# Reordering one core's DMA issues and step tables in a fused attention and FP4 feed-forward layer

### What does this kernel compute?

```python
def attention(x):
    c_kv = x @ W_dkv.T
    q = (x @ W_dq.T @ W_uq.T).reshape(B, T, nh, hs)
    q_lat = jnp.einsum('bqhd,hdl->bhql', q, k_eff)
    attn = jnp.einsum('bhql,bkl->bhqk', q_lat, c_kv) / sqrt(hs)
    attn = jax.nn.softmax(jnp.where(causal[None, None], attn, -jnp.inf), axis=-1)
    y_lat = jnp.einsum('bhqk,bkl->bhql', attn, c_kv)
    return jnp.einsum('bhql,hld->bqhd', y_lat, v_eff).reshape(B, T, C)

def ffn(x):                      # fp4_linear quantises x and the weight in blocks of 16
    h = jax.nn.silu(fp4_linear(x, w_gate)) * fp4_linear(x, w_up)     # 352 wide
    return fp4_linear(h, w_down)

x = layernorm(x + attention(x))
x = layernorm(x + ffn(x))
```

### What was edited?

Two things are changed, and no instruction is added or removed.

SyncE's order: `max_rows_in(b, 2)` now stands ahead of `operands_in(b + 1, 0)` instead of behind it; and the store of the second chunk of batch b - 1 moves from the end of body b to the start of body b + 1, behind the load of `xp` and the last quad's operands.

The tables: about 90 of their numbers move, most by 1 to 3 steps. A few lines stand for them.

```diff
     NEXT = {
-        "xt": [9, 11], "k": [14, 15], "krest": [18, 20], "q": [21, 21], "v": [19, 25],
+        "xt": [7, 9], "k": [14, 15], "krest": [18, 21], "q": [21, 21], "v": [19, 25],
     }
     LAST = {
-        "x1t": [1, 30], "down": [45, 45, 66, 66],
+        "x1t": [1, 29], "down": [45, 45, 65, 65],
     }
...
-        "xdiv": [69, 13], "xexp": [69, 15], "xmagic": [70, 15], "xround": [70, 17],
+        "xdiv": [69, 12], "xexp": [70, 14], "xmagic": [70, 14], "xround": [70, 18],
...
-        "zstat0": [53, 67], "zstat1": [58, 69], "zmean": [60, 69], "zrstd": [60, 69], "znorm": [62, 71],
+        "zstat0": [49, 67], "zstat1": [56, 70], "zmean": [60, 70], "zrstd": [60, 71], "znorm": [62, 71],
...
     TAIL_LAST = {
-        "x1t": [63, 63, 79, 79], "down": [86, 86, 101, 101],
+        "x1t": [60, 63, 79, 82], "down": [85, 87, 98, 104],
     }
...
-        "zstat0": [86, 86, 101, 101], "zmean": [88, 88, 111, 111], "zrstd": [88, 88, 111, 111], "znorm": [90, 91, 111, 111],
+        "zstat0": [86, 87, 103, 105], "zmean": [86, 87, 113, 116], "zrstd": [88, 88, 113, 116], "znorm": [90, 90, 113, 116],
...
                 if b > 0:
                     operands_in(b, QUADS - 1)
+                if b > 1:
+                    sp.wait_ge(fin_p.sem, fin_p.at(b - 2, 1))
+                    sp.dma_start(out[b - 2, CHUNK:T].rearrange("(n p) c -> p n c", p=P), z[:, 1, :, :]).then_inc(stored[1].sem, 16)
...
                 if b + 1 < B:
                     for a in range(QUADS):
                         scratch_out(b + 1, a)
-                    operands_in(b + 1, 0)
                 max_rows_in(b, 2)
                 if b + 1 < B:
+                    operands_in(b + 1, 0)
                     operands_in(b + 1, 1)
...
                     residual_in(b + 1, 0)
                     max_rows_in(b + 1, 0)
-                if b > 0:
-                    sp.wait_ge(fin_p.sem, fin_p.at(b - 1, 1))
-                    sp.dma_start(out[b - 1, CHUNK:T].rearrange("(n p) c -> p n c", p=P), z[:, 1, :, :]).then_inc(stored[1].sem, 16)
```

More of the change, by code:

```diff
@@ L145, in build @@
     FFN = {
-        "gate": [4, 8, 17, 24, 30, 36, 41, 48], "up": [6, 14, 22, 27, 32, 37, 42, 50], "clamp": [4, 8, 18, 27, 32, 36, 44, 49],
-        "ln": [5, 13, 21, 27, 32, 38, 44, 49], "sig": [6, 14, 22, 28, 33, 39, 45, 49], "h": [6, 14, 24, 31, 33, 39, 48, 50],
-        "amax": [10, 15, 24, 31, 35, 41, 49, 52], "hwide": [10, 17, 25, 32, 39, 41, 49, 52], "hinv": [10, 17, 25, 32, 39, 41, 49, 52],
-        "hdiv": [10, 18, 25, 32, 40, 41, 49, 52], "hexp": [11, 21, 26, 34, 43, 43, 50, 54], "hmagic": [12, 21, 27, 36, 44, 44, 51, 55],
@@ L150, in build @@
-        "hround": [13, 21, 27, 36, 44, 45, 52, 55], "ht": [16, 26, 31, 40, 47, 49, 58, 62],
+        "gate": [4, 8, 17, 24, 30, 35, 41, 48], "up": [6, 14, 22, 27, 32, 36, 42, 50], "clamp": [4, 8, 17, 27, 32, 35, 44, 49],
+        "ln": [6, 14, 22, 28, 32, 37, 45, 50], "sig": [6, 14, 22, 28, 33, 38, 45, 50], "h": [6, 14, 23, 30, 33, 38, 48, 52],
+        "amax": [10, 15, 24, 31, 34, 42, 48, 52], "hwide": [10, 15, 24, 31, 37, 42, 48, 52], "hinv": [10, 17, 25, 32, 39, 42, 49, 53],
+        "hdiv": [10, 17, 25, 32, 39, 42, 49, 53], "hexp": [11, 21, 26, 33, 40, 44, 50, 54], "hmagic": [12, 21, 27, 36, 42, 44, 51, 55],
@@ L160, in build @@
[L160 removed]
+        "lnstat0": [66, 3], "lnstat1": [65, 4], "lnmean": [66, 6], "lnrstd": [66, 6], "lnnorm": [69, 8], "xamax": [69, 11], "xinv": [69, 12],
+        "xdiv": [69, 12], "xexp": [70, 14], "xmagic": [70, 14], "xround": [70, 18],
     }
     NORM2 = {
[L163 removed]
+        "zstat0": [49, 67], "zstat1": [56, 70], "zmean": [60, 70], "zrstd": [60, 71], "znorm": [62, 71],
@@ L164, in build @@
     }
     TAIL_FFN = {
-        "gate": [64, 66, 69, 74, 81, 81, 85, 87], "up": [65, 70, 73, 76, 83, 83, 85, 89], "clamp": [64, 68, 72, 74, 81, 81, 85, 87],
-        "ln": [64, 70, 72, 76, 81, 83, 85, 87], "sig": [65, 70, 72, 76, 81, 83, 85, 87], "h": [66, 70, 73, 76, 83, 84, 90, 90],
-        "amax": [67, 70, 74, 76, 83, 84, 90, 92], "hwide": [67, 72, 74, 76, 83, 85, 90, 92], "hinv": [67, 72, 74, 77, 83, 86, 90, 92],
-        "hdiv": [67, 72, 74, 77, 83, 86, 90, 92], "hexp": [67, 72, 74, 77, 83, 86, 90, 92], "hmagic": [68, 72, 74, 77, 85, 88, 91, 92],
@@ L170, in build @@
-        "hround": [70, 73, 74, 77, 86, 89, 97, 97], "ht": [73, 75, 78, 79, 90, 96, 100, 100],
+        "gate": [64, 66, 69, 70, 83, 83, 87, 89], "up": [66, 70, 73, 77, 85, 85, 87, 93], "clamp": [64, 66, 70, 72, 83, 83, 87, 91],
+        "ln": [65, 68, 72, 75, 83, 86, 88, 91], "sig": [65, 69, 72, 75, 83, 86, 88, 93], "h": [66, 70, 73, 78, 85, 86, 92, 94],
+        "amax": [66, 70, 74, 78, 85, 86, 93, 94], "hwide": [66, 71, 74, 78, 85, 86, 93, 95], "hinv": [67, 71, 74, 78, 85, 87, 93, 95],
+        "hdiv": [67, 71, 74, 78, 85, 87, 93, 95], "hexp": [67, 73, 75, 78, 85, 87, 93, 97], "hmagic": [68, 74, 75, 78, 86, 88, 93, 97],
@@ L171, in build @@
+        "hround": [68, 76, 77, 78, 88, 89, 97, 97], "ht": [74, 78, 78, 79, 89, 94, 98, 98],
     }
     TAIL_LAST = {
-        "x1t": [63, 63, 79, 79], "down": [86, 86, 101, 101],
+        "x1t": [60, 63, 79, 82], "down": [85, 87, 98, 104],
     }
@@ L176, in build @@
         "lnstat0": [52, 54, 76, 76], "lnmean": [54, 54, 76, 76], "lnrstd": [54, 54, 76, 76], "lnnorm": [54, 54, 78, 78], "xamax": [54, 54, 79, 79],
-        "xinv": [54, 54, 79, 79], "xdiv": [54, 54, 79, 79], "xexp": [54, 54, 79, 79], "xmagic": [54, 54, 79, 79], "xround": [56, 56, 79, 79],
+        "xinv": [54, 54, 81, 81], "xdiv": [56, 57, 81, 81], "xexp": [57, 60, 81, 81], "xmagic": [57, 60, 81, 81], "xround": [57, 63, 81, 81],
     }
     TAIL_NORM2 = {
-        "zstat0": [86, 86, 101, 101], "zmean": [88, 88, 111, 111], "zrstd": [88, 88, 111, 111], "znorm": [90, 91, 111, 111],
+        "zstat0": [86, 87, 103, 105], "zmean": [86, 87, 113, 116], "zrstd": [88, 88, 113, 116], "znorm": [90, 90, 113, 116],
     }
```

2 lines of the change are left out of this document (1 added, 1 removed).

### What does the profiler show before the change?

One profiled execution on the slowest core, in us unless ns is written; L12 is line 12 of the kernel. 1 busy time (PEld: TensorE's weight loads), 2 busy tenths in 40 slices (PEclk: granted clock), 3 DMA queues, 4 the chain that ended last, 5 costly groups with the idle time before them and its releaser, 6 DMA issues.

```text
span 675.3 us, 15248 instructions
## 1 busy us (share of the span) xinstructions
PE 538.9 (80%) x5866; PEld 248.4 (37%) x5866; DVE 508.4 (75%) x867; ACT 437.4 (65%) x663; POOL 334.6 (50%) x518
## 2 busy tenths in 40 slices
PE   6285989788798899988897998987988888696443
PEld 3132343333243344434343435344434334232323
DVE  1498786688888778788797778797787875728774
ACT  3311776577687778786687878775678878755320
POOL 5620122110456865655676756656567547618352
PEclk9655999999999999999899999999799999978666
DMA  3498007702120293020320760020300000000000
GB/s 83 105 219 177 1 4 162 168 3 57 50 55 19 51 208 74 1 58 17 85 54 1 168 150 15 19 56 19 74 17 5 1 2 4 0 17 17 0 10 23
DMA packets 33625, 37.98 MB, mean 56 GB/s; under 512 B 5344, under 2 KB 19616, under 8 KB 33552
## 3 DMA queue, kind: packets, MB, share of 16 engines
q1 hardware_dynamic: 33552, 37.00, 23.3%
HBM read 19.64 MB, written 16.78 MB: 54 GB/s over the span
## 4 chain that ended last, share of the span: by engine, by line
PE 42%; DVE 25%; issue 10%; POOL 10%; ACT 8%; DMA 3%; SPq 2%; POOLq 0%; DVEq 0%; ACTq 0%
PE yt_ps L703 13%; DVE top L996 13%; PE ring L665 6%; PE ring L682 6%; PE misc L617 3%; PE misc L635 3%; ACT probs L856 2%; PE ring L649 2%; DMA q_op<-top_t 2%; PE misc L587 2%; PE misc L602 2%; POOL h L1481 1%; PE misc L591 1%; DVE gu L1091 1%; DVE x_amax L1068 1%
## 5 line engine op out<-in xcount | busy, mean ns | idle before, releaser
L996 DVE TENSOR_REDUCE top<-ring 128x2 f32<-128x1024 f32 (+1 forms) x320 | 312.2, 1004 | 74.5 <-PE ring L649 37.7
L856 ACT ACTIVATE probs<-ring 128x1024 f32<-128x1024 f32 x288 | 291.8, 1025 | 66.9 <-PE ring L649 37.7
L703 PE MATMUL yt_ps<-probs,v_op 128*32 128x512 f32 (+3 forms) x1536 | 160.8, 507 | 1.7 <-ACT probs L856 1.6
L665 PE MATMUL ring<-k_op,q_op 56*128 56x512 f16 (+3 forms) x768 | 125.2, 348 | 33.8 <-DMA q_op<-scratch_q 13.5
L682 PE MATMUL ring<-q_op,k_op 59*128 59x512 bf16 (+3 forms) x768 | 120.8, 337 | 29.3 <-DVE top L996 17.5
L665 PEld LDWEIGHTS ring<-k_op,q_op 56*128 56x128 bf16 x768 | 37.9, 95 | 150.2 <-issue 95.0
L682 PEld LDWEIGHTS ring<-q_op,k_op 59*128 59x128 f16 x768 | 37.3, 94 | 95.5 <-issue 47.7
L1470 POOL TENSOR_TENSOR r<-r,yq 128x128 f32<-128x128 f32 x32 | 15.0, 468 | 97.6 <-DVE yq L1038 97.6
L649 PE MATMUL ring<-ident,mask_s 64*128 64x64 bf16 x1024 | 58.2, 196 | 0.0
L649 PEld LDWEIGHTS ring<-ident,mask_s 64*128 64x128 bf16 x1024 | 46.6, 100 | 17.6 <-issue 3.1
L649 PEld LDWEIGHTS ring<-ident,mask_t 64*128 64x128 bf16 x1024 | 45.5, 97 | 15.8 <-issue 2.6
(11 more groups left out here) (197 smaller groups left out, 766.3 us busy)
## 6 DMA issues: line engine op xcount, KB each, us to landing
q_op<-scratch_q SPq DMA_DIRECT2D x30, 224.0 KB
k_op<-scratch_k SPq DMA_DIRECT2D x30, 224.0 KB
scratch_k<-k_part SPq DMA_DIRECT2D x32, 192.0 KB, 3.3
scratch_q<-q_part SPq DMA_DIRECT2D x32, 128.0 KB, 3.0
scratch_q<-q_part SPq DMA_DIRECT2D x16, 192.0 KB, 3.3
xp<-in_L_attn_x_dram SPq DMA_DIRECT2D x4, 512.0 KB, 5.3
r<-in_L_attn_x_dram SPq DMA_DIRECT2D x8, 256.0 KB, 2.9
out_dram<-z SPq DMA_DIRECT2D x6, 256.0 KB, 2.2
```

What stands on the lines that cost most here:

```text
L665: last = nc.tensor.matmul(ring[slot][:, e, at:at + n], q_op[lo:lo + ROWS, pair, i * P:(i + 1) * P], k_op[lo:lo + ROWS, pair, kc * CHUNK:kc ...
L703: last = nc.tensor.matmul(yt_ps[32 * q:32 * (q + 1), lo:CHUNK], v_op[:, j, 4 * a + q, :], probs[:, place[tile] % P_RING, q % 2, at:at + CH ...
L856: nc.scalar.activation(probs[:, n % P_RING, :, :], ring[(2 * n + 1) % 3][:, :, :], ACT.Exp, scale=SCALE).then_inc(t_exp.sem, 1)
L996: last = nc.vector.tensor_reduce(top[:, kc, :, p, i], ring[slot][:, :, at:at + w], AX.X, ALU.max)
```

### How fast was the old version?

| | |
|---|---|
| median of 3 runs | 678.11 us (676.76 to 678.29) |
| profiled execution, its own time | 677.1 us |
| its span in the trace | 675.3 us |
| busy: TensorE / VectorE / ScalarE / GpSimd | 538.9 / 508.4 / 437.4 / 334.6 us |
| mean granted TensorE clock | 0.91 of full |

### What was expected?

No engine was full (TensorE busy 80%, VectorE 75%); waits of one in-order engine for another took the rest. Terms summed to -8.8 us: span 666.5, 668.3 with surroundings, forecast 669.3 us for the median, range 662 to 676.5.

### What happened to the run time?

Change in run time: -1.0%.

The changed kernel takes **671.97 us** (median of 6 runs, 669.66 to 673.47). The kernel before, run beside it, takes 678.25 us (6 runs, 676.76 to 680.47). The ratio is 0.9899, 95% interval 0.9872 to 0.9927: 6.3 us faster, where 8.8 were forecast. The profiled execution took 670.44 us, with a span of 668.6 against 675.3.

What follows compares the result with a forecast made beforehand.

Steps and rivals of the forecast that it cites:

- part a: Step 0.36: rows issued ahead of operand loads end TensorE's 3.17 us idle time before L682; -3.0 us.
- the loaded case: Rows' landing time with other loads in front of them, 5.5 us in the nearest trace rows.
- the unloaded one: Rows' landing time with nothing in front of them, 2.2 us; the estimate was taken near this end.
- Rival 2: Rows land late behind the scratch writes anyway; the tables pay 5.8 us: 672.3 us; chance 0.12.
- Part b: Second chunk's store, moved behind `xp` and the last operands: nothing waited for these; 0, bounds -1 to 0.
- Part c: Steps 14 and 15, bodies 1 and 2: exponent ahead of k shortens ScalarE's 2.14 us wait; -1.0 us.
- Part d: Ends of bodies: maximum ahead of exponent and statistics, against TensorE's 2.23 us wait at step 2.71; -1.0 us.
- Rival 4: Slower: step 70 late in bodies 1 and 2, next starts fall to low clock; about 682.5 us; chance 0.08.
- Part e: Steps 3.60 to 3.66: one `x1t` with its read-out leaves the path where TensorE waits 4.56 us; -1.3 us.
- Part f: Tail's end: earlier `down` operations and tighter tiles, less a second mean and rstd chain; -2.5 us.
- The other moves: About 70 other table numbers within the bodies: work shifted 1 to 3 steps; 0, bounds -4 and +4.
- Rival 1: Only SyncE's order pays, since the tables' gains are taken back by later steps: 675.1 us; chance 0.20.

Runs made afterwards that it cites:

- rows_only: Kernel before with only the rows of unit 2 moved ahead of the next batch's operands: 673.49 us, ratio 0.9948.
- store_only: Kernel before with only the second chunk's store moved behind the last operands: 676.27 us, ratio 0.9992.
- tables_rows: Changed kernel with the second chunk's store put back behind the rows of the next body: 677.31 us, ratio 0.9983.
- sp_only: Kernel before with the whole of SyncE's new order (rows and store moved), old tables: 669.70 us, ratio 0.9905.
- x17_means: Changed kernel with second-chunk rounding back at step 17 and the last two quarters' mean, rstd and normalisation back at 113: 671.52 us, ratio 0.9903.
- rows_2t: Kernel before with the rows of unit 2 moved and two `top_t` buffers, store and tables as before: 670.50 us, ratio 0.9887.
- sp_d: Kernel before with SyncE's whole new order and only the new table numbers for the ends of bodies: 672.46 us, ratio 0.9916.
- tables_only: Kernel before with all of the new tables and SyncE's old order: 682.66 us, ratio 1.0077.

### Why was the prediction right or wrong?

The forecast was 669.3 us, within 662 to 676.5; 671.97 was measured. The sign was right, and so was the largest term, part a. Of the 5.8 us that the tables were to pay, nothing is left, and the 3 us that stand in their place came with the store's move, which was put at nothing. That the total lies as near as it does is luck: two errors took each other back.

**Part a, -3.0: right.** 3.2 us of TensorE's wait are gone, rows_only measured 3.5, and body 0 is 3 us shorter at an equal clock. TensorE asked for the rows 3.46 us after the second one was issued and did not wait, so they landed within that: sooner than the 5.5 us of the loaded case, though no row shows whether they took the 2.2 of the unloaded one. Rival 2, with the rows late behind the scratch writes, is out: TensorE asked for them at 123.64, 4.25 us after the issue began, and they were there. The Trainium skill ("DMA: Bandwidth & Descriptors", Queues, rings and completion order) would have the rows' increment wait for the scratch writes of the same DMA engine, issued up to 119.4 us. It may have, but within those 4.25 us.

**Part b, 0: right for the store moved alone, wrong for the change.** store_only says 0; tables_rows against the changed kernel says 5.3 us at the medians, 0.9983 to 0.9899 in ratios; and sp_only against rows_only says 2.9, with the tables of before. The step that failed is "neither was waited for: no idle time of TensorE in bodies 1 to 3 ends with them". It looked at TensorE's waits in the profile of before alone. The wait belonged to ScalarE and to `top_t`, it stood there with 0.44 us, and its price of 3.9 us appeared only where that copy came earlier, by the clock at the start of body 3 and, by about 1 us, by the tables. The landing of 4.68 us in the earlier trace rows was the same transfer. The terms were not independent: without the store's move the tables are a loss (tables_rows 0.9983, rows_only 0.9948).

**Part c, -1.0: the step was right, the sum wrong.** Steps 12 to 18 are 1.2 us shorter in body 1; the next six are 1.8 us longer. The prediction asked what is late next for ScalarE, and not for GpSimd, whose rounding moved into the k work. Beside it VectorE's L982 takes 1.56 us instead of 0.74. Moving the rounding back by a step gives 0.8 us of it back at an equal clock (x17_means); the other 1.0 us was not taken apart.

**Part d, -1.0: the wait moved.** It was said that exponential 70 still stands behind the quantisation, "so the 2.23 are not won as such"; the 2.10 us wait for it are that. Body 3's first six steps take 10.50 us at 1.00 behind it. Rival 4 had the clock with the opposite sign. But sp_only and rows_2t, without part d, also start at 1.00 and take 11.50. So the full clock is not shown to be part d's; the 1.0 us between 11.5 and 10.5 can be the tables', and sp_d is still no faster than sp_only.

**Part e, -1.3: not there.** Steps 3.54 to the end of body 3 took 36.9 us before and take 37.4. One `x1t` did leave the wait that both stood behind, but TensorE now waits for that one by itself:

```profile
580.71 0.66 PE L611 MATMUL misc<-ident,xq 128*128 128x128 f32 x2 [3.39 <-DVE xq L1165]
```

The quantisation on VectorE set the time in either order.

**Part f, -2.5: the pieces at the very end right, the gain ahead of them absent.** TensorE and VectorE at the tail's end of the changed kernel, to be held against the earlier trace rows:

```profile
657.58 0.87 PE L623 MATMUL ring<-ident,hx 128*128 128x128 f32 x3 [1.08 <-DVE hx L1131]
658.24 2.77 PE L635 MATMUL misc<-wd_t,h_t 128*128 128x128 f32 x12
...
661.05 0.42 DVE L1191 TENSOR_TENSOR z<-misc,x 128x256 f32<-128x256 f32 x1 [2.76 <-PE misc L635]
...
663.31 0.42 DVE L1211 TENSOR_TENSOR z<-z,mv 128x256 f32<-128x256 f32 x1 [1.16 <-POOL rstd L1410]
...
665.48 0.43 DVE L1211 TENSOR_TENSOR z<-z,mv 128x256 f32<-128x256 f32 x1 [1.13 <-POOL rstd L1410]
665.94 0.42 DVE L1213 TENSOR_TENSOR z<-z,rstd 128x256 f32<-128x256 f32 x1
```

The last `down` starts 0.66 us behind the last transpose, before 3.23. As it then takes 2.77 us and not 2.06, that is 1.9 us won (1.7 predicted). The second chain of mean and rstd makes 5.31 us out of the 4.42 from the last sum to the end in the kernel before: +0.9, as predicted, and x17_means takes it away again. But the last transpose comes 50.2 us after the tail's start, against 49.9: the -1.3 and -0.4 ahead of it are +0.3. The price that the prediction named, VectorE's operations stretched beside GpSimd, was paid. VectorE in the tail by form, the changed kernel and then the kernel before:

```profile
L1213 DVE TENSOR_TENSOR z<-z,rstd 128x256 f32<-128x256 f32 x4 | 2.3, 576 | 0.1
L1144 DVE TENSOR_TENSOR x<-r,mv 128x256 f32<-128x256 f32 x2 | 2.1, 1068 | 0.0
```

```profile
L1213 DVE TENSOR_TENSOR z<-z,rstd 128x256 f32<-128x256 f32 x4 | 1.7, 425 | 0.1
L1144 DVE TENSOR_TENSOR x<-r,mv 128x256 f32<-128x256 f32 x2 | 0.8, 420 | 0.0
```

VectorE is busy 46.01 us in the tail instead of 44.55, on as good as the same operations: 1.5 us more, where the prediction warned of 2.0.

**The other moves, 0 with ±4.** tables_only lies 5.2 us above the kernel before. Its wait of 3.92 us for `top_t` doesn't account for that: its body 3 opens with six steps of 14.7 us, and the kernel before, at the low clock, took 14.4. In the profiles body 3 as a whole is 146.4 us against 141.7, so over 4 us of it lie behind those six steps; they were not taken apart. Against the changed kernel, with its 10.5 us there, the wait does count in full.

**Rival 1**, that only SyncE's order pays, is what happened; it had 0.20. It was priced at 675.1 because it took the order to be part a alone, and the store's part was missing from it.

### What carries over to other kernels?

A wait of a few tenths of a microsecond behind a queue is a warning, not a small term: list the in-order queue behind it, and ask how large it grows when the waiting engine comes 3 or 4 us sooner, be it by your edits or by a stretch that happens to run at the full clock. If a queue holds a wait on a slow producer, put the transfers that free a buffer ahead of it, or double the small buffer, which here did as much as the reordering. And measure the parts alone and in pairs: here one part was worth 0 alone and 5 us beside the others, and a set of 183 numbers was worth nothing.
